# First loads of an attention and FFN kernel: constants made on chip, three operands issued by ScalarE, FFN weights in 8 KB rows

## What was changed

The two constants `ident` and `block64` are no longer loaded: GpSimd makes the identity from ones by a select, VectorE makes the block matrix by three fills. The keys' weights, the first context and the queries' weights are issued by ScalarE as its first instructions. SyncE issues the values' weights ahead of the mask, and the second context without waiting for the first. In DRAM the FFN weights of two units lie side by side in one row of 8 KB for each partition, where they were two rows of 4 KB. The first two units come by two transfers, with a semaphore of its own for the first, issued before the fills of GpSimd. TensorE and ScalarE turn the normalised rows before the first group sum is quantised, and VectorE quantises the first unit before it converts the mask.

```diff
@@ sync
             for b in range(B):
                 sp.dma_start(xs[0:SQ, b, :], x[b]).then_inc(x_ld[b], 16)
-            sp.dma_start(block64[:, :], block_h).then_inc(block_ld, 16)
-            sp.dma_start(ident[:, :], ident_h).then_inc(ident_ld, 16)
+            sp.dma_start(wv_s[:, :, :], wv).then_inc(wv_ld, 16)
             sp.dma_start(mask8[:, :, :].rearrange("p b s -> p (b s)"), mask.to_broadcast([P, B * SK])
                          ).then_inc(mask_ld, 16)
-            sp.dma_start(wk_s[:, :, :], wk).then_inc(wk_ld, 16)
-            sp.dma_start(ctx_s[:, 0, :, :], ctxT[0]).then_inc(ctx_ld[0], 16)
-            sp.dma_start(wq_s[:, :, :], wq).then_inc(wq_ld, 16)
             sp.dma_start(kaux_s[ROW_AUX:ROWS, :], kaux).then_inc(kaux_ld, 16)
             sp.dma_start(kcol_s[ROW_AUX:ROWS, :], kcol).then_inc(kcol_ld, 16)
-            sp.dma_start(wv_s[:, :, :], wv).then_inc(wv_ld, 16)
-            sp.wait_ge(ctx_ld[0], 16)
             sp.dma_start(ctx_s[:, 1, :, :], ctxT[1]).then_inc(ctx_ld[1], 16)
@@ gpsimd
             def fetch(i):
-                pool.dma_start(w_ffn[:, 2 * i:2 * i + 2, :], w_all[2 * i:2 * i + 2].rearrange("u p n -> p u n")
+                pool.dma_start(w_ffn[:, 2 * i:2 * i + 2, :].rearrange("p u n -> p (u n)"), w_all[i]
                                ).then_inc(raw_ld[i], 16)
...
+            pool.dma_start(w_ffn[:, 0, :], w_all[0][:, 0:UNIT]).then_inc(first_ld, 16)
+            pool.dma_start(w_ffn[:, 1, :], w_all[0][:, UNIT:2 * UNIT]).then_inc(raw_ld[0], 16)
             nc.gpsimd.memset(minus_half[:, :], -0.5).then_inc(set_done, 1)
             nc.gpsimd.memset(onesf[:, :], 1.0).then_inc(set_done, 1)
-            fetch(0)
             pool.wait_ge(set_done, 2)
+            nc.gpsimd.affine_select(out=ident[:, :], in_=onesf[:, :], pattern=[[-1, P]], compare_op=ALU.is_equal,
+                                    fill=0.0, base=0, channel_multiplier=1).then_inc(ident_done, 1)
@@ scalar
-                    act.wait_ge(raw_ld[u // 2], 16)
+                    act.wait_ge(raw_ld[u // 2] if u else first_ld, 16)
...
+            act.dma_start(wk_s[:, :, :], wk).then_inc(wk_ld, 16)
+            act.dma_start(ctx_s[:, 0, :, :], ctxT[0]).then_inc(ctx_ld[0], 16)
+            act.dma_start(wq_s[:, :, :], wq).then_inc(wq_ld, 16)
+            size_to(1)
+            for b in range(B):
+                turned(b)
+            quant_to(1)
             size_to(2)
-            quant_to(1)
-            for b in range(B):
-                turned(b)
             quant_to(ACT_AT["k0"])
@@ vector
+            V.memset(block64[:, :], 0.0).then_inc(block_set, 1)
+            dve.wait_ge(block_set, 1)
+            for low, high in blocks:
+                V.memset(block64[low:high, low:high], 2.0 ** -7).then_inc(block_done, 1)
             for step in (statistics, aggregate, z_of):
                 for b in range(B):
                     step(b)
+            quant_to(1)
             mask_float()
             mask_some()
-            quant_to(1)
@@ tensor
-            pe.wait_ge(ident_ld, 16)
+            pe.wait_ge(ident_done, 1)
+            for b in range(B):
+                turn(b, 4 + b)
             quant_to(1)
-            for b in range(B):
-                turn(b, 4 + b)
             quant_to(PE_AT["k0"])
@@ layouts
+    w_all = w_all.reshape(NU // 2, 2, P, UNIT).transpose(0, 2, 1, 3).reshape(NU // 2, P, 2 * UNIT)
```

More of the change, by code:

```diff
@@ L78, in ffn_target, with xattn_ffn @@
     return max(even, needed if half else 0)
-def xattn_ffn(nc, x, ctxT, mask, wq, wk, wv, wo, w_all, qaux, kaux, kcol, ident_h, block_h, out):
+def xattn_ffn(nc, x, ctxT, mask, wq, wk, wv, wo, w_all, qaux, kaux, kcol, out):
     with ExitStack() as ctx:
@@ L94, in xattn_ffn @@
         onesf = sb("onesf", [P, P], F32)
+        blocks = ((0, 64), (64, P))
         minus_half = sb("minus_half", [P, 2], F32)
@@ L164, in many @@
             return [sem(n) for n in names.split()]
-        ident_ld, block_ld, mask_ld, kaux_ld, kcol_ld, set_done = many(
-            "ident_ld block_ld mask_ld kaux_ld kcol_ld set_done")
+        mask_ld, kaux_ld, kcol_ld, set_done, block_set, block_done, ident_done = many(
+            "mask_ld kaux_ld kcol_ld set_done block_set block_done ident_done")
         mask_f, some_done, factor_done, mterm_done, krow_done = many(
@@ L189, in xattn_ffn @@
         raw_ld = [sem(f"raw_ld{i}") for i in range(NU // 2)]
+        first_ld = sem("first_ld")
         block = ctx.enter_context(nc.Block())
@@ L380, in z_high @@
                   ).then_inc(zh_done, 1)
-            size_to(2)
-            quant_to(1)
+            act.dma_start(wk_s[:, :, :], wk).then_inc(wk_ld, 16)
+            act.dma_start(ctx_s[:, 0, :, :], ctxT[0]).then_inc(ctx_ld[0], 16)
+            act.dma_start(wq_s[:, :, :], wq).then_inc(wq_ld, 16)
+            size_to(1)
             for b in range(B):
                 turned(b)
+            quant_to(1)
+            size_to(2)
             quant_to(ACT_AT["k0"])
@@ L684, in quant_to @@
                     else:
-                        pe.wait_ge(block_ld, 16)
+                        pe.wait_ge(block_done, 2)
                     for e in range(2):
@@ L934, in constants @@
     kcol[2, 2] = MASK_K
[L935 to L938, removed]
+    return {"qaux": qaux.reshape(ROW_MAX - ROW_AUX, NH * SQ), "kaux": kaux, "kcol": kcol}
 def layouts(x, ctx_2048, mask_BxS2_bf1, L0_xattn_Wq, L0_xattn_Wk, L0_xattn_Wv, L0_xattn_Wo,
```

## The program it belongs to

```python
def ternary_quant(w, g=64):                 # w in bf16, groups of 64 along the last axis
    scale = clip(mean(abs(w_g)), 1e-08, None)
    q = clip(round(w_g / scale), -1, 1)
    return w + (q * scale - w)

def xattn(query, key, value, mask, Wq, Wk, Wv, Wo):   # 16 query heads, 4 key heads, dh = 32
    Q, K, V = query @ Wq / sqrt(dh), key @ Wk, value @ Wv
    scores = einsum("bqghd,bkgd->bghqk", Q, K) + alibi_slope * (k - q)
    scores = where(mask, scores, finfo.min)
    return (softmax(scores) @ V) @ Wo

def ffn(x, w_gate_up, w_proj):              # hidden size 2048
    gate, up = split(x @ ternary_quant(w_gate_up).T)
    return rms_norm(silu(gate) * up) @ ternary_quant(w_proj).T

x = x + xattn(layernorm(x), ctx, ctx, mask, Wq, Wk, Wv, Wo)   # x 16x100x512, ctx 16x361x512, f32
x = x + ffn(layernorm(x), w_gate_up, w_proj)
```

## The kernel as it stood

| | |
|---|---|
| time, median of 3 runs (lowest to highest) | 158.8 us (158.22 to 159.32) |
| span of the profiled execution, slowest core (core 0) | 158.5 us |
| spans of the 8 cores | 151.3 to 158.5 us |
| busy: TensorE, VectorE, ScalarE, GpSimd | 74%, 77%, 63%, 15% |
| DMA queues: hardware, software | 7.16 MB in 4286 packets, 6.29 MB in 3264 packets |

### One profiled run, no edit

One profiled execution on the slowest core, in us unless ns is written; L12 is line 12 of the kernel. 1 busy time (PEld: TensorE's weight loads), 2 busy tenths in 40 slices (PEclk: granted clock), 3 DMA queues, 4 the chain that ended last, 5 costly groups with the idle time before them and its releaser, 6 DMA issues.

```text
span 158.5 us, 2197 instructions; the slowest of 8 cores (151.3 to 158.5 us)
## 1 busy us (share of the span) xinstructions
PE 117.1 (74%) x776; PEld 72.9 (46%) x786; DVE 122.6 (77%) x223; ACT 99.9 (63%) x146; POOL 23.6 (15%) x31
## 2 busy tenths in 40 slices
PE   0003799995593378897789898559699999999980
PEld 0002359974242033222223332339499688789630
DVE  0503658966594997999998799789999959978961
ACT  3006918869296725796687746699999997652100
POOL 3530000000382910260000002200000000000140
PEclk9999999999967555569969999759999999999999
DMA  4898999847788807069990000000000000000003
GB/s 114 106 92 261 272 234 250 177 133 152 119 175 284 134 2 132 2 92 168 184 212 10 4 0 0 0 0 0 2 4 0 0 4 0 2 4 0 0 0 103
DMA packets 7560, 13.58 MB, mean 86 GB/s; under 512 B 933, under 2 KB 3300, under 8 KB 7294
## 3 DMA queue, kind: packets, MB, share of 16 engines
q0 software_dynamic: 3264, 6.29, 25.3%
q1 hardware_dynamic: 4286, 7.16, 16.6%
HBM read 18.49 MB, written 1.19 MB: 124 GB/s over the span
## 4 chain that ended last, share of the span: by engine, by line
PE 45%; DMA 17%; DVE 15%; ACT 10%; SPq 5%; issue 5%; POOL 1%; ACTq 0%; DVEq 0%
PE ps L694 17%; DMA ctx_s<-in_ctxT 10%; PE ps L788 7%; PE ps L895 6%; DMA kst<-k_dram 4%; PE ps L776 3%; DMA k_dram<-kstage 3%; PE ps L687 3%; PE ps L882 3%; ACT big L369 3%; PE ps L755 3%; ACT qs L341 2%; DVE mrow L584 2%; SPq L226 2%; ACT qg L344 2%
## 5 line engine op out<-in xcount | busy, mean ns | idle before, releaser
L332 ACT ACTIVATE qa<-w_ffn 128x1024 bf16<-128x1024 bf16 x24 | 25.4, 1066 | 14.4 <-DMA w_ffn<-in_w_all 14.4
L341 ACT ACTIVATE qs<-ps 128x1024 bf16<-128x1024 f32 x24 | 24.8, 1032 | 9.5 <-PE ps L687 9.5
L687 PE MATMUL ps<-qa,block 128*128 128x512 bf16 x38 | 15.0, 461 | 18.3 <-ACT qa L332 14.3
L344 ACT ACTIVATE qg<-w_ffn 128x1024 bf16<-128x1024 bf16 x24 | 25.6, 1068 | 0.0
L694 PE MATMUL ps<-ctx_s,w_ffn 128*128 128x200 f16 x256 | 24.4, 255 | 0.2 <-DVE big L642 0.2
L694 PEld LDWEIGHTS ps<-ctx_s,w_ffn 128*128 128x128 bf16 x256 | 23.0, 101 | 2.3 <-issue 1.0
L755 PE MATMUL ps<-kst,qst 101*100 101x361 f16 x32 | 10.7, 460 | 9.7 <-DVE mx L577 3.6
L577 DVE TENSOR_REDUCE mx<-ps 100x2 f32<-100x722 f32 x16 | 13.8, 902 | 5.2 <-PE ps L755 5.1
L487 DVE TENSOR_TENSOR qd<-qa,qs 128x1024 bf16<-128x1024 bf16 x24 | 16.4, 682 | 0.0
L491 DVE TENSOR_TENSOR qd<-qd,qs 128x1024 bf16<-128x1024 bf16 x24 | 16.3, 681 | 0.0
L460 DVE TENSOR_TENSOR qd<-qd,w_ffn 128x1024 bf16<-128x1024 bf16 x24 | 16.3, 680 | 0.0
(11 more groups left out here) (67 smaller groups left out, 155.9 us busy)
## 6 DMA issues: line engine op xcount, KB each, us to landing
w_ffn<-in_w_all POOLq DMA_DIRECT2D x12, 512.0 KB, 11.8
ctx_s<-in_ctxT SPq DMA_DIRECT2D x2, 722.0 KB, 13.4
wq_s<-in_wq SPq DMA_DIRECT2D x1, 1024.0 KB, 18.2
wo_s<-in_wo SPq DMA_DIRECT2D x1, 1024.0 KB, 8.8
qst<-q_dram SPq DMA_DIRECT2D x6, 100.0 KB, 4.1
kst<-k_dram SPq DMA_DIRECT2D x6, 90.2 KB, 4.6
xs<-in_x SPq DMA_DIRECT2D x2, 200.0 KB
q_dram<-qstage SPq DMA_DIRECT2D x2, 200.0 KB, 3.5
```

The source lines that it names most:

```text
L332: A(qa[:, u % RING, :], w_ffn[:, u, :], ACT.Abs, scale=2.0).then_inc(abs_done, 1)
L341: A(qs[:, u % RING, :], ps_scale, ACT.Copy).then_inc(scale_done, 1)
L344: A(qg[:, u % RING, :], w_ffn[:, u, :], ACT.Sign).then_inc(sign_done, 1)
L687: last = nc.tensor.matmul(ps[:, e, :], block64[:, :], qa[:, u % RING, e * 512:(e + 1) * 512], start=True, stop=True)
```

## Measured

Run time went up by 2.0%.

The changed kernel takes 161.7 us (median; 161.49 to 162.18, 4 runs) against 158.7 us (158.22 to 159.32) before: ratio 1.020, 95% interval 1.016 to 1.024. It is slower by 3 us, clear of the noise; whether by more than 2% the interval leaves open.

The account below looks back on a forecast made before the run. Arriving operands were taken as the bound: earlier issue and fuller first 12 us give 5 to 6 us, the second context costs about 3, so query weights come 3 us earlier; 158.8 - 3 = 155.8 us, range 151.5 to 159.5.

Parts of the forecast that it names:

- Operands earlier: Operands of the projections: context at 11 to 13 us, 6 us sooner; query weights near 20 us, 3 us earlier.
- The first unit at 6 to 8 us and not on the chain: First FFN weight unit, at 13.12 us before, comes at 6 to 8 us, easing the first quantisation, itself not on the chain.
- The second context's early issue costs 3 us: DMA engines shared with the query weights: second context, 722 KB that waited until 18.5 us, costs about 3 us.
- 8 KB rows as a help: Second pair of weight units, at 24.06 us before, follows in larger rows, so TensorE finds it ready.
- A shift at the query store reaches the end: From the query store on, one chain through DRAM round trip and attention: the 3 us gain reaches the end nearly whole.
- The way to the other side: Second context and three queues at once land query weights 2 to 3 us later, kernel 161 us; chance of slower 0.15.

## Review

### Why the prediction was wrong

The forecast was 155.8 us, in a range of 151.5 to 159.5; measured were 161.7 us, against 158.7 before. The main cause: issuing the context and the keys' and query weights on ScalarE. The three loads then compete from the first microsecond with x and the first FFN weight units, and the engines' lists want those units before they touch the projections. Put alone into the kernel before, this issue makes it slower by 1.8% (1.3 to 2.3%), of the 2.0% that the whole change costs. On core 0, from 4 to 14 us, GpSimd's queue had 44.3% of the DMA engines' time before and 26.0% with this part alone; SyncE's, which carries x, had 46.5% and 15.7%.

- *Operands earlier: right.* The forecast had the context at 11 to 13 us and the query weights near 20. They landed at 10.7 and 16.7 us on the slowest core, before at 18.5 and 22.9 on that of the kernel before. That the chip moves little in these microseconds was true of core 0, which moved 1.26 MB from 4 to 14 us before and 2.44 MB with the issue on ScalarE alone; four of the other cores had moved 2.40 to 2.57 MB before, so there the operands came early at the expense of other loads.
- *The first unit at 6 to 8 us and not on the chain: wrong, and this is the step that failed.* The forecast had the first weight unit land 5 to 7 us sooner than before and counted it as no part of what holds the keys; that the new queue would delay it was given no price. It was in use at 13.2 to 14.8 us on the 8 cores, against 10.0 to 13.1 for both units before. And it was on the chain: TensorE's list has the group sums of the first two units ahead of the keys. The trace of the kernel before showed that already: on its slowest core TensorE came from the list to the keys at 17.5 us and waited only 1.11 us for the context (the row below), and on four of the 8 cores it showed no such wait at all. An earlier context alone could bring little more than 1 us, where the prediction took its whole 15.12 us in the chain for the bound; TensorE's waits for the context and then for the query weights came to 1.53 us on that core and to 3.68 us at most on any. In the changed kernel the slowest core waited until 20.11 us for the second unit and started its keys at 22.04 us, 11 us after the context had landed.
  The timeline of core 0 of the kernel before:

```profile
18.61 4.52 PE L694 MATMUL ps<-ctx_s,wk_s 128*128 128x361 f32 x8 [1.11 <-DMA ctx_s<-in_ctxT]
```

- *The reordered lists: not priced.* ScalarE now handles the turned rows and all of the first unit before the second unit's absolute values. Even where the second unit was filled on chip, it came to it 4.05 us after the first, where the two had followed at once; on four cores of the changed kernel this list, and not the second unit's landing, set when the keys began. And the turned rows stand first, so x, whose second half was in use at 7.4 instead of 4.6 us in the median of the cores, holds the list too: with both first units filled on chip in both kernels, the changed one took 158.0 us and the one before 156.7.
- *The second context's early issue costs 3 us: wrong.* With it held again until the first had landed, the kernel took 162.0 us against 161.7. It waits its turn in SyncE's queue behind the mask anyway.
- *8 KB rows as a help: wrong.* The forecast had them bring the second pair of units in time. That pair was indeed there when ScalarE reached it, on all 8 cores, but with 4 KB rows in the changed kernel it was too. With the operands back on SyncE the kernel took 162.0 us with 8 KB rows and 159.0 with 4 KB. The larger rows let the FFN weights of later units move more in the same time (0.45 to 0.57 MB instead of 0.33 to 0.42 from 14 to 20 us on the 8 cores) and SyncE's queue, with the query weights, less (0.89 to 1.09 MB instead of 1.08 to 1.24), so the first query product started at 24.6 instead of 20.8 us in the median. With the operands on ScalarE the rows cost nothing more (161.1 to 163.1 us with 4 KB), since the queries wait for the list and not for their weights. These are two causes, each enough for the loss, which is why undoing either alone left it whole.
- *A shift at the query store reaches the end: right, with the other sign.* The store moved by 3.9 us and the span by 3.7, both as medians of the cores.
- *The way to the other side* was given as query weights 2 to 3 us late, and 161 us. The time was near, the mechanism was not that of the changed kernel, whose query weights were early; it is that of the kernel with the loads on SyncE and 8 KB rows.

The Trainium skill, page "DMA: Bandwidth & Descriptors", section "Queues, rings and completion order", says that each DMA engine takes its queues in turn, a packet at a time. By that rule, a third queue takes from both others at once, which is what the shares on core 0 show, though in unequal parts (58.4% for ScalarE's, 26.0% for GpSimd's and 15.7% for SyncE's). If the packets that the profile counts are those of the rule, a queue with larger packets also moves more bytes per turn; the 8 KB rows agree, with 1.07 MB in 285 packets on core 3 from 14 to 26 us against 0.87 MB in 441 with 4 KB.

What stays open: by what steps larger rows and an added queue each slow the others inside a DMA engine, since the traces show only shares; and how much of the 2% belongs to the new lists, since no run undid them alone. With the loads on SyncE and 4 KB rows the kernel that keeps the new lists took 159.0 us, level with the kernel before, so the lists cost something, if anything, only where x and the units are late.

### What to carry to other kernels

When a load is moved forward, list what the in-order engines do before they use it, and price the landing of each of those inputs under the new mix of queues: a transfer that waits behind none is paid for by all that share its DMA engines. Put the bytes that the lists want first, first; an operand that is early by 8 us is worth nothing while a 512 KB read in front of it is late by 3. When undoing one part of a change brings nothing back, undo two: a second bound can hold the same time.

### What the runs showed that was not expected

A late operand can be paid twice. With the loads on SyncE and 8 KB rows, TensorE had idled 2.36 us for the query weights on core 3, and then ran its first 16 query products in 4.65 us instead of 2.97. The windows of that core show the granted clock as the third column from the end, before the DMA share and GB/s: 0.64 in the mean, with 0.50 (1.2 GHz of 2.4) from 27 to 29 us, and 1.00 in the kernel with 4 KB rows, where TensorE had been busy right up to the products.

```profile
25.70:30.50 4.80, 4.73 (x18) 4.54 (x19) 3.07 (x9) 0.20 (x1) 0.00 (x0) 0.64 0.76 195
```

```profile
22.60:25.60 3.00, 3.00 (x18) 2.73 (x18) 2.10 (x8) 1.74 (x3) 0.00 (x0) 1.00 1.08 250
```

It wasn't so on every core. With 8 KB rows the products took 4.65 or 4.66 us on cores 0, 1, 3 and 6, after waits of 1.90 to 2.36 us, and 2.97 or 2.98 on the other four, after 0.98 to 1.47 us and, on core 7, after 2.77 us. On core 2 of the kernel before they took 4.66 us as well, after 2.49 us. So the length of the wait alone doesn't say whether the clock falls. Cores 0, 3 and 6 were also those with the latest query stores, 35.0 to 35.3 us, so 1.7 us of the loss there is the clock and not the landing.
